# Target rows of an attention layer by one-hot products, and wider relation products in the last layer of a four-layer graph network

**Profile.** The page is one execution under the profiler, slowest core; times in us unless marked ns, Lnnn a source line. Parts: engine busy times, 40 slices in busy tenths (PEclk is TensorE's granted clock), DMA queues, the critical chain, the costliest instruction groups (busy, mean ns, idle before and its releaser), DMA issues. The chain is left out here.

```text
span 5231.9 us, 76334 instructions
## 1 busy us (share of the span) xinstructions
PE 3706.3 (71%) x23857; PEld 2882.3 (55%) x24143; DVE 2989.8 (57%) x7089; ACT 1017.1 (19%) x2350; POOL 2879.3 (55%) x2649
## 2 busy tenths in 40 slices
PE   6685666666678445555555697699998299998894
PEld 5675555555556323333333576588877166665673
DVE  8775555555555713232332677788885555223776
ACT  7684111111110211111111001211110211111002
POOL 0000677777772277777777233777740476663334
PEclk9898776766668755555555799899999586777997
DMA  5132111111112311111111133322222333332235
GB/s 118 57 93 71 35 38 38 37 37 38 37 38 67 127 46 38 38 38 37 38 38 36 47 90 101 104 67 69 70 71 81 138 104 93 98 96 66 76 89 133
DMA packets 364386, 357.82 MB, mean 68 GB/s; under 512 B 168716, under 2 KB 256318, under 8 KB 364022
## 3 DMA queue, kind: packets, MB, share of 16 engines
q1 hardware_dynamic: 226198, 236.58, 15.6%
q0 software_dynamic: 75264, 65.18, 6.1%
q10 hardware_dynamic: 62560, 51.34, 2.9%
HBM read 234.89 MB, written 130.78 MB: 70 GB/s over the span
## 5 line engine op out<-in xcount | busy, mean ns | idle before, releaser
L1023 POOL DMA_INDIRECT edges_got<-x,cols_dst x784 | 793.4, 1012 | 242.6 <-issue 238.5
L1358 POOL DMA_INDIRECT edges_got<-x,cols_src x392 | 409.4, 1044 | 242.7 <-issue 136.8
L1193 POOL DMA_INDIRECT edges_got<-x,cols_dst x392 | 450.5, 1149 | 123.4 <-issue 119.3
L824 POOL TENSOR_TENSOR sums_win<-sums_win,alpha 128x512 f32<-128x512 f32 x196 | 224.8, 1147 | 515.4 <-DMA sums_win<-msgs 515.2
L735 POOL DMA_INDIRECT sorted_src<-edges_moved,edges_place x392 | 437.4, 1116 | 125.5 <-issue 123.6
L1037 PE MATMUL edges_turned<-ident,edges_got 128*128 128x128 f32 x392 | 109.3, 434 | 548.0 <-DMA edges_got<-x,cols_dst 548.0
L935 POOL DMA_INDIRECT edges_got<-y,cols_dst x392 | 399.7, 1020 | 154.8 <-issue 154.5
L1128 DVE TENSOR_TENSOR edges_outs<-edges_sent_p,edge_b 128x256 f32<-128x256 f32 x98 | 41.6, 424 | 720.4 <-PE edges_sent_p L1053 720.4
L642 DVE CUSTOM_DVE_ANT_0 edges_picked<-edges_found,edges_lo_hot 128x256 bf16<-128x256 f32 x392 | 165.1, 421 | 433.3 <-DMA sorted_src<-edges_moved,edges_place 420.5
L865 PEld LDWEIGHTS edges_sums<-edges_win,edges_step_hot 128*128 128x128 f32 x3136 | 386.7, 194 | 29.6 <-issue 6.3
L865 PEld LDWEIGHTS sums_sums<-sums_win,sums_step_hot 128*128 128x128 f32 x3136 | 380.4, 192 | 29.1
(11 more groups left out here) (369 smaller groups left out, 8064.4 us busy)
## 6 DMA issues: line engine op xcount, KB each, us to landing
edges_win<-msgs SPq DMA_DIRECT2D x196, 256.0 KB
sums_win<-msgs SPq DMA_DIRECT2D x196, 256.0 KB
x<-acc ACTq DMA_DIRECT2D x84, 448.0 KB
msgs<-edges_outs SPq DMA_DIRECT2D x294, 128.0 KB
edges_keys<-step_keys SPq DMA_DIRECT2D x98, 256.0 KB
edges_got<-x,cols_dst POOLq DMA_INDIRECT x1176
prepare_xin<-xpad SPq DMA_DIRECT2D x98, 128.0 KB, 2.2
y<-prepare_yw SPq DMA_DIRECT2D x98, 128.0 KB, 1.7
```

Source lines behind the costliest of these rows:

```text
L824: nc.gpsimd.tensor_tensor(rows, rows, n.alpha[:, bass.ds(e, WIN)].unsqueeze(2).broadcast_to([P, WIN, D]), ALU.mult).then_inc(weighed, 1)
L1023: pool.indirect_dma_start(out=got[:, m, c, end * D:(end + 1) * D], out_offset=None, in_=rows, in_offset=bass.IndirectOffsetOnAxis(ap=n.col ...
L1193: pool.indirect_dma_start(out=got[:, m, c, :], out_offset=None, in_=rows, in_offset=bass.IndirectOffsetOnAxis(ap=n.cols_dst[:, g, 0, c:c + ...
L1358: pool.indirect_dma_start(out=got[:, g % GOT, c, :], out_offset=None, in_=rows, in_offset=bass.IndirectOffsetOnAxis(ap=n.cols_src[:, g, c: ...
```

**Starting point.**

| what | value |
|---|---|
| median of 3 runs | 5275.46 us (5271.4 to 5278.14) |
| the profiled execution's own time | 5233.57 us |
| its span | 5231.9 us |
| TensorE matmul busy | 3706.3 us (71%) |
| VectorE busy | 2989.8 us (57%) |
| ScalarE busy | 1017.1 us (19%) |
| GpSimd busy | 2879.3 us (55%) |
| HBM read and written | 70 GB/s over the span |

**Computes.**

```python
# layer 1, src = senders, dst = receivers
sent, recv = nodes[src], nodes[dst]
edges = sent @ We + We_b
x = mish(edges @ Ws + Ws_b + recv @ Wr + Wr_b)
logits = x @ Wa + Wa_b
weights = softmax of logits over the edges of one dst
out = segment_sum(weights * edges, dst)

# layer 3
Wh, Wr = H @ W_node.T, rel_emb[rel] @ W_rel.T
e = leaky_relu(Wh[src] @ a[:D] + Wh[dst] @ a[D:2*D] + Wr @ a[2*D:], 0.2)
alpha = softmax of e over the edges of one src
out = segment_sum(alpha * (Wh[dst] + Wr), src)
```

**Modification.** In layer 1 the second gather of each tile goes. A window loads eight tiles of node rows and the steps' keys, broadcast to all partitions; VectorE compares the keys with the partition's number, TensorE multiplies the resulting one-hot with the node rows, VectorE adds the sums into `acc`, ScalarE copies them beside the gathered rows, and a DMA puts the nodes' own rows back into `acc`. The first 50 windows (`HEAD`) come before the groups, then one with every second group. PSUM for this is made free by single buffers for `z_p` and `score_p`. In layer 3 the three parts of a relation's row are multiplied in one product 195 wide and summed by VectorE; most rousing products are left out. In the preparing phase the scaling of rows moves from ScalarE to VectorE, a whole group at a time. The node tables are laid out with 400 tiles to a partition in place of 392, and the step keys are made in the ordering by target as well.

```diff
+HEAD = WINDOWS // 2 + 1
 # prepare_phase
-                for c in range(G):
-                    last = nc.scalar.activation(yw[:, g % 4, c, :], both_p[g % 3][:, c, 0:D], ACT.Copy,
-                                                scale=n.inv[:, g * G + c:g * G + c + 1])
...
+                nc.vector.tensor_tensor(yw[:, g % 4], both_p[g % 3][:, :, 0:D], per_node(n.inv, g), ALU.mult).then_inc(yw_made, 1)
...
-                    last = nc.vector.scalar_tensor_tensor(
-                        n.acc[:, g * G + c, :], both_p[g % 3][:, c, D:2 * D],
-                        root[:, g * G + c:g * G + c + 1], yw[:, g % 4, c, :], ALU.mult, ALU.add)
+                nc.vector.tensor_tensor(n.acc[:, tiles, :], both_p[g % 3][:, :, D:2 * D], per_node(root, g),
+                                        ALU.mult).then_inc(own_made, 1)
+            def add_rows(g):
...
+                nc.vector.tensor_tensor(n.acc[:, tiles, :], n.acc[:, tiles, :], yw[:, g % 4], ALU.add).then_inc(rows_added, 1)
 # gat_phase
-    GOT = 3
+    GOT, NEAR = 4, 3
+    need = lambda g: (G * g + G - 1 + TILES) // WIN
...
-        z_p = [ps(f"z_p{m}", [P, E]) for m in range(2)]
+        z_p = ps("z_p", [P, E])
...
+            def load_near(w):
+                m = w % NEAR
+                if w >= NEAR:
+                    sp.wait_ge(spread_made, w - NEAR + 1)
+                sp.dma_start(keys[:, m], n.step_keys[w * WIN:(w + 1) * WIN, :].rearrange("s e -> (s e)").unsqueeze(0)
+                             .broadcast_to([P, WIN * P])).then_inc(near_in[m], 16)
...
+                sp.dma_start(rows_of(near[:, m]), tiles_of(rows, v, WIN)).then_inc(near_in[m], 16)
+            def restore(g):
+                sp.wait_ge(placed, g + 1)
+                sp.dma_start(rows_of(n.acc[:, g * G:(g + 1) * G, :]), tiles_of(rows, g * G, G)).then_inc(restored, 16)
...
-                for end in range(2):
-                    for c in range(G):
+                for c in range(G):
...
+            def expand(w):
...
+                if w >= 2:
+                    pe.wait_ge(spread_added, w - 1)
+                rouse(pe, n, rows_of(spread[w % 2]), AWAKE if w % 24 == 0 else 1 + STIR if w < HEAD else 1)
+                pe.wait_ge(near_in[w % NEAR], 32 * (w // NEAR + 1))
+                pe.wait_ge(node_hots_made, w + 1)
+                for i in range(WIN):
+                    mm = pe.matmul(rows_of(spread[w % 2])[:, bass.ds(at[i], D)], lhsT=node_hot[:, w % 2, i * P:(i + 1) * P],
+                                   rhs=rows_of(near[:, w % NEAR])[:, bass.ds(at[WIN + i], D)], start=False, stop=False,
+                                   skip_group_check=True)
+                mm.then_inc(spread_made, 1)
...
-            in_turn([(turn, 1), (preact, 2), (sent, 2), (score, 7)])
+            for w in range(HEAD):
+                expand(w)
+            in_turn([(by_two(expand, HEAD), 0), (turn, 2), (preact, 3), (sent, 3), (score, 8)])
...
+            def place(g):
+                act.wait_ge(spread_added, need(g) + 1)
...
+                nc.scalar.copy(got[:, g % GOT, :, D:P], n.acc[:, g * G:(g + 1) * G, :]).then_inc(placed, 1)
...
+                nc.vector.tensor_scalar(node_hot[:, w % 2], keys[:, w % NEAR], n.part[:, 0:1], None,
+                                        ALU.is_equal).then_inc(node_hots_made, 1)
+            def add_spread(w):
...
+                nc.vector.tensor_tensor(to, to, spread[w % 2][:], ALU.add).then_inc(spread_added, 1)
 # att_phase
-                stir(1)
...
-                    pe.matmul(msg[g % 2][:, c, :], lhsT=feat[:, g % 2, edges], rhs=n.node_w[:], start=True, stop=False)
                     for h in range(2):
-                        for part in range(3):
-                            mm = pe.matmul(msg[g % 2][:, c, :], lhsT=hot[:, g % 2, h, edges], rhs=n.rel_rows[:, h, part, :],
-                                           start=False, stop=(h == 1 and part == 2))
+                        pe.matmul(msg[g % 2][:, c, 0:3 * A], lhsT=hot[:, g % 2, h, edges],
+                                  rhs=n.rel_rows[:, h].rearrange("r s d -> r (s d)"), start=(h == 0), stop=False,
+                                  skip_group_check=True)
+                    mm = pe.matmul(msg[g % 2][:, c, 0:A], lhsT=feat[:, g % 2, edges], rhs=n.node_w[:], start=False, stop=True,
+                                   skip_group_check=True)
                 mm.then_inc(msg_made, 1)
-                stir(STIR)
...
-                rouse(pe, n, rows_of(spread[w % 2]), AWAKE if w % 16 == 2 else STIR)
+                rouse(pe, n, rows_of(spread[w % 2]), 1)
...
+            def sum_parts(g):
...
+                nc.vector.tensor_reduce(outs[:, g % 4], msg[g % 2][:, :, 0:3 * A].rearrange("p c (s d) -> p c d s", s=3),
+                                        AX_X, ALU.add).then_inc(outs_made, 1)
```

More of the change, by code:

```diff
@@ L43 @@
 NCH = TILES // J
+ROWS = P * ROOM
+HEAD = WINDOWS // 2 + 1
 AWAKE = 16
@@ L131, in node_group, with tiles_of @@
     return table.rearrange("(p g c) d -> p g (c d)", p=P, c=G)[:, bass.ds(g, 1), :].rearrange("p o f -> p (o f)")
+def tiles_of(table, first, count):
+    return table.rearrange("(p t) d -> p t d", p=P)[:, bass.ds(first, count), :].rearrange("p t d -> p (t d)")
 def rows_of(tile):
@@ L439, in _ @@
             sp.dma_start(n.msgs[:, TILES:ROOM, :].rearrange("p t d -> p (t d)"), zeros[:]).then_inc(filled, 16)
+            for table in (n.y, n.x1, n.x2, n.x3):
+                sp.dma_start(tiles_of(table, TILES, WIN), zeros[:]).then_inc(filled, 16)
             for table in (n.sorted_dst, n.sorted_src):
@@ L509, in copy_turned @@
                 nc.scalar.copy(xt[0:D, g % 2], xt_p[g % 2][:].rearrange("p c e -> p (c e)")).then_inc(xt_copied, 1)
[L511 to L515, removed]
-                for c in range(G):
-                    last = nc.scalar.activation(yw[:, g % 4, c, :], both_p[g % 3][:, c, 0:D], ACT.Copy,
-                                                scale=n.inv[:, g * G + c:g * G + c + 1])
-                last.then_inc(yw_made, 1)
-            in_turn([(copy_turned, 3), (scale_rows, 5)] + by_group(hist.scalar(act)))
+            in_turn([(copy_turned, 3)] + by_group(hist.scalar(act)))
         @block.vector
@@ L529, in _, with scale_rows @@
             nc.vector.tensor_tensor(n.inv_deg[:], n.inv[:], n.inv[:], ALU.mult)
-            def own_rows(g):
-                dve.wait_ge(yw_made, g + 1)
-                for c in range(G):
-                    last = nc.vector.scalar_tensor_tensor(
-                        n.acc[:, g * G + c, :], both_p[g % 3][:, c, D:2 * D],
-                        root[:, g * G + c:g * G + c + 1], yw[:, g % 4, c, :], ALU.mult, ALU.add)
-                last.then_inc(own_made, 1)
-            in_turn([(own_rows, 6)] + by_group(hist.vector(dve)))
+            def scale_rows(g):
+                dve.wait_ge(both_made, g + 1)
+                if g >= 4:
+                    dve.wait_ge(yw_out[g % 4], 16 * (g // 4))
+                    dve.wait_ge(rows_added, g - 3)
+                nc.vector.tensor_tensor(yw[:, g % 4], both_p[g % 3][:, :, 0:D], per_node(n.inv, g), ALU.mult).then_inc(yw_made, 1)
+            def own_rows(g):
+                tiles = slice(g * G, (g + 1) * G)
+                nc.vector.tensor_tensor(n.acc[:, tiles, :], both_p[g % 3][:, :, D:2 * D], per_node(root, g),
+                                        ALU.mult).then_inc(own_made, 1)
+            def add_rows(g):
+                tiles = slice(g * G, (g + 1) * G)
+                dve.wait_ge(own_made, g + 1)
+                dve.wait_ge(yw_made, g + 1)
+                nc.vector.tensor_tensor(n.acc[:, tiles, :], n.acc[:, tiles, :], yw[:, g % 4], ALU.add).then_inc(rows_added, 1)
+            in_turn([(scale_rows, 5), (own_rows, 5), (add_rows, 6)] + by_group(hist.vector(dve)))
+            dve.wait_ge(rows_added, NG)
             hist.prefix(dve)
@@ L972, in gat_phase @@
         outs = sb("outs", [P, 4, G, D])
+        near = sb("near", [P, NEAR, WIN, D])
+        keys = sb("keys", [P, NEAR, WIN * P], BF16)
+        node_hot = sb("node_hot", [P, 2, WIN * P])
         turned = [ps(f"turned{m}", [P, G, P]) for m in range(2)]
-        z_p = [ps(f"z_p{m}", [P, E]) for m in range(2)]
+        z_p = ps("z_p", [P, E])
         sent_p = [ps(f"sent_p{m}", [P, G, D]) for m in range(2)]
-        score_p = [ps(f"score_p{m}", [P, G]) for m in range(2)]
+        score_p = ps("score_p", [P, 2, G])
+        spread = [ps(f"spread{m}", [P, WIN, D]) for m in range(2)]
         gathered = [sem(f"gathered{m}") for m in range(GOT)]
@@ L995, in gat_phase @@
         pads_set = sem("pads_set")
+        near_in = [sem(f"near_in{m}") for m in range(NEAR)]
+        node_hots_made = sem("node_hots_made")
+        cleared = sem("cleared")
+        spread_made = sem("spread_made")
+        spread_added = sem("spread_added")
+        placed = sem("placed")
+        restored = sem("restored")
         flat = lambda a: a.rearrange("p c e -> p (c e)")
@@ L999, in gat_phase @@
```

(103 more changed lines are left out.)

44 lines of the change are left out of this document (20 added, 24 removed).

**After the run.** Change in run time: -8.6%.

The kernel takes 4,821.8 us (4,817.7 to 4,824.9) for 5,273.9 us: a ratio of 0.914, with a 95% interval of 0.913 to 0.916, or 452 us less. The profiled execution took 4,817.7 us, its span is 4,816.0 us.

The account below looks back on a forecast made before the run. It took layer 1's edge phase as bound by GpSimd issuing gathers and the last layer by TensorE; 5,275 - 300 (layer 1) - 100 (last layer) - 25 (preparing) + 12 (step keys) = 4,862 us, predicted as 4,860, range 4,770 to 4,990.

Parts of the forecast that it names:

- Layer 1, forecast 300 us: Layer 1's edge phase: halved gathers, with 150 us, 570 us and a 20 us tail, take 740 us, 300 us less.
- The first 50 windows were put at 150 us: Layer 1, before the first group: 50 windows at 3.0 us each, as in the weighted sums, take 150 us.
- The loop was put at 5.8 us a group: Layer 1's groups with the other 48 windows between them: 5.8 us a group, 570 us; gathers' floor 5.3 us.
- the low clock alone at 8 us: Layer 1's loop: TensorE needs 5.9 us a group at the low clock plus 2 us for half a window.
- guessed from the last layer: Layer 1's loop: the last layer's 0.78 clock at 95% busy was the reason to take 5.8 us, not 8.
- The last layer, forecast 100 us: Last layer's edge phase: 5.6 us a group, just above the gathers' floor, 100 us less.
- the step on TensorE: Last layer: TensorE is the limit; eight wide products replace 24 narrow ones and most rousing products (62 us) go.
- The 652 us: Last layer before the change: 392 gathers take 652 us, with TensorE as the limit.
- forecast 25 us less and 12 us more: Preparing phase: ScalarE hands scaling to VectorE in wider pieces, 25 us less; transposing and storing step keys adds 12 us.
- the prediction's sum, 4,862 us: Whole kernel: 5,275 - 300 - 100 - 25 + 12 = 4,862 us.
- The slow case: Layer 1's loop at low clock, waits in series, 10 us a group; last layer gains nothing: about 5,320 us; slower 0.04.

**Why the prediction was right.**

**The main cause.** Layer 1's edge phase was paced by GpSimd issuing 784 gathers of 128 rows, and the change leaves 392. With that layer alone put back the kernel took 5,133.9 us, so it carries 312 of the 452 us. That it is the gathers, and not a faster TensorE, is shown from both sides, by one execution each. With one gather a tile and no products the phase fell from 1,042 to 538 us; with all products and the second gathers issued again for nothing, the kernel took 5,272.3 us, as slow as before the change, while TensorE ran at a granted clock (its share of full speed) of 0.52 and was busy 72% of the time. Before the change the DMA engines were busy 15% there, and GpSimd's idle time was all gaps between its own instructions, so nothing points to the transfers as what set the pace.

The Trainium skill, on the page "DMA: Bandwidth & Descriptors", section "SWDGE vs HWDGE vs iDMA", says that for transfers issued from GpSimd a core there computes the descriptors in software. That it is software no run here shows. What the traces show is the price: in layers 1 to 3 a gather holds GpSimd 0.997 us at the median in each of these kernels, whatever TensorE does beside it.

**Layer 1, forecast 300 us, measured 312.** The steps held one by one. The first 50 windows were put at 150 us by the stretch of the weighted sums (3.0 us a window); ScalarE got its first rows 155 us after the first gather. There TensorE was the fullest engine: in the 150 us from 1,815 to 1,965 us, groups by line of the changed kernel show

```profile
L1085 PE MATMUL edges_spread<-edges_near,edges_node_hot 128*128 x814 | 96.6, 272 | 0.0
L805 PE MATMUL edges_spread<-zero_b 128*128 128x512 bf16 x174 | 46.3, 381 | 15.9 <-issue 15.9
L1179 DVE TENSOR_SCALAR edges_node_hot<-edges_keys,part 128x1024 f32<-128x1024 bf16 x51 | 38.3, 752 | 31.3 <-DMA edges_near<-x 31.3
```

(busy us, mean ns, idle before): TensorE's one-hot products take 97 us and rousing 46, it is busy 134 of the 150 us at a granted clock of 1.00, and VectorE's one-hots cost 38 us beside it. Whether these 46 us of rousing were needed, no run shows. The loop was put at 5.8 us a group and took 5.77, above the gathers' 5.3. The prediction put the low clock alone at 8 us and guessed from the last layer that a fuller TensorE would be granted more. That guess came true here, at 98% busy and 0.68 to 0.76, but as a guess: in the last layer of the same kernel a full TensorE got 0.50. The products still cost 187 us against one gather with no products, 148 us of it before the first rows come out.

**The last layer, forecast 100 us, measured 102 by the median and 66 between the two profiles.** The prediction took TensorE as the limit, took off what wide products save and what most of the rousing products take (they multiply by zero and keep TensorE busy), and came to 5.6 us a group, just above the 5.3 us of the gathers. It took 5.73, but the step on TensorE failed: the forecast had no fall of the clock in it, and TensorE stayed the limit, 100% busy at 0.50, where it had been granted 0.62 to 0.90 before, by stretches of 100 us. What the change saved in instructions it partly gave back in clock, since the rousing that kept the clock up went. With the rousing kept beside the wide products the kernel took 4,797.0 us, at a clock of 0.81 to 0.89 and 5.38 us a group: those 25 us the change leaves lying. Leaving the rousing out had helped beside the narrow products (4,862.9 us for 4,923.8), and that doesn't carry over. So neither half explains the gain alone: width without rousing is worth 41 us, the missing rousing beside narrow products 61. Why the same rousing lifts the clock to 0.81 to 0.89 beside wide products, and to 0.60 to 0.91 beside narrow ones, no run shows.

That 100 met 102 is luck. The 652 us from which the forecast subtracted 98 groups of 5.6 us hold 37.5 us of idle time ahead of the first gather, as the timeline of the kernel before shows:

```profile
4161.53 1.22 POOL L1358 DMA_INDIRECT edges_got<-x,cols_src  x1 [37.53 <-issue]
```

(start, us, what ran, idle time before it.) Without them the same 5.6 us a group make 66 us in place of 100, which is what the two profiles show. And of the 102 us, found by putting the last layer alone back, 17 us stand in layer 1's phase in the traces and 86 in the last layer.

The Trainium skill, on the page "TensorE: Matmul & The Clock Gate", section "What's actually happening", has TensorE throttled by default and says that activity releases the throttle. The trace agrees in layer 1 (0.53 at 56% busy, 0.71 at 98%), but in the last layer 100% busy by the profile went with 0.50 for 400 us on end, so a full busy share is no sign of the upper level; the measurement decides.

**The preparing phase and the step keys, forecast 25 us less and 12 us more, measured 37 us less and nothing.** The last row of the preparing phase is stored 36.9 us earlier, 2.42 us a group for 2.79, and the first gather of layer 0 behind the ordering starts 36.9 us earlier too (501.6 for 538.5 us), so transposing and storing the keys cost nothing that shows; 30.3 us of it are left when layer 1 begins. ScalarE, which the prediction relieved, fell from 82 to 64 of 100 us, and TensorE and VectorE rose to 95; no run puts this phase alone back. These two terms were mis-sized, by 24 of the 40 us by which the prediction's sum, 4,862 us, was too high; layer 1 gave the next 12. The three shares, 312 + 102 + 37, make 451 of the 452 us measured, closer than they are known, with 17 us of the second outside its layer. The slow case that the prediction named, 10 us a group in layer 1 and no gain in the last layer, did not come; its own terms (150 + 98 x 10 us for 1,041, 25 less, 12 more) make about 5,350 us and not 5,320.

**What to carry to other kernels.**

Where GpSimd's gathers pace a phase, count them: rows that are sorted along one end can be made by one-hot products on engines that idle, and the gain stops where TensorE takes over or where products must run ahead of the loop uncovered. Count idle time only from a phase's first instruction on: here 37.5 us lay ahead of it. Judge filler products that hold the clock up together with the work beside them: the same filler cost 61 us beside narrow products and gave back 25 us beside wide ones. Read the granted clock beside the busy share, since a full TensorE may be a slow one.

**What the runs showed of the hardware.**

TensorE stayed at the lower level, 0.50, from 3,900 to 4,300 us at 100% busy with products 195 and 65 columns wide, with one product of 512 columns of zeros a window, and was granted 0.81 to 0.89 when four to five more of these a group stood between them. In layer 1's loop, where eight f32 products a window came between the others, it was granted 0.68 to 0.76 at 98% busy. In seven runs the kernel before varied by 34 us (5,255 to 5,290 us) with its mean clock between 0.763 and 0.751, the longest at the lowest, more than the changed kernel with its steady 0.50 in the last layer (4,817.7 to 4,824.9 us).
